# Edge steps of a graph layer: SyncE's one-row fetches given to GpSimd, and GpSimd's first five steps taken from the sort's first groups

## What was changed

- SyncE no longer fetches rows one by one: its list, its registers and its slot are gone. The ring has nine slots instead of eight and one beside it, and the ten steps go to GpSimd like the others.
- The row numbers of the first five steps (`opening_rows`) are loaded during the sort, from the sorted list's part that the sort's first six groups have already made final, and shifted on VectorE there. GpSimd takes these steps' numbers from it.
- GpSimd no longer drains its queue between the sort and the steps, and no longer waits for the others' fence or for the first part of the list; it waits for the list only ahead of its step five.

```diff
+    OPENING = 5
...
+        opening_rows = sb(ctx, "dst_rows_of_the_opening", [PARTS, OPENING * QUAD], i32)
...
+                if i == AHEAD_LOADS:
+                    e.wait_ge(ahead_listed, 16 * (1 + i))
+                    e.dma_start(opening_rows[:, :].rearrange("p (t u) -> p t u", u=1),
+                                slist[AHEAD * PARTS:(AHEAD + OPENING * QUAD) * PARTS, :].rearrange("(t e) u -> e t u", e=PARTS),
+                                allow_slow_non_contiguous=True).then_inc(ahead_listed, 16)
...
-        RING, LOB = 8, 2
+        RING, LOB = 9, 2
...
-        slot = sb(lists, "gathered", [PARTS, RING + 1, QUAD, SLOT], f32)
-        sync_rows = sb(lists, "rows_for_sync", [NSP, STEP_ROWS], i32)
+        slot = sb(lists, "gathered", [PARTS, RING, QUAD, SLOT], f32)
...
         def gpsimd_lists(e):
-            e.drain().then_inc(fences["gpsimd"], 1)
-            e.wait_ge(list_rows_made, 1)
+            e.sem_inc(fences["gpsimd"], 2)
+            e.wait_ge(ahead_rows_made, 3)
...
-                i = q // PERIOD
-                if i < NSP:
-                    share = 2 * CHUNK
-                    r0 = (q % PERIOD // QUADS_PER_CHUNK - 2) * share
-                    if r0 == 0 and i:
-                        e.wait_ge(totalled, i * PERIOD)
-                    for r in range(max(r0, 0), min(r0 + share, STEP_ROWS), CHUNK):
-                        e.load(regs, sync_rows[i:i + 1, r:r + CHUNK])
-                        for m in range(CHUNK):
-                            row = e.snap(regs[m], min_val=0, max_val=N)
-                            p_ = (r + m) % PARTS
-                            e.dma_start(slot[p_:p_ + 1, RING, (r + m) // PARTS, 0:ROW],
-                                        table[bass.ds(row, 1), :]).then_inc(rows_by_sync[i % 2], 16)
...
-                if by_sync(q) or ahead(q):
+                if ahead(q):
                     continue
...
+                if q == OPENING:
+                    e.wait_ge(list_rows_made, 1)
-                if ring_no(q) == FIRST:
+                if q == FIRST:
                     e.wait_ge(lows_taken, 1)
-                if ring_no(q) >= RING:
-                    e.wait_ge(totalled, ring_step(ring_no(q) - RING) + 1)
+                if q >= RING:
+                    e.wait_ge(totalled, q - RING + 1)
...
+                    rows = opening_rows[:, t - AHEAD:t - AHEAD + 1] if q < OPENING else gidx[:, t:t + 1]
                     e.indirect_dma_start(slot[:, r, j, 0:ROW], None, table,
-                                         bass.IndirectOffsetOnAxis(ap=gidx[:, t:t + 1].bitcast(u32), axis=0)).then_inc(gathered[r], 16)
+                                         bass.IndirectOffsetOnAxis(ap=rows.bitcast(u32), axis=0)).then_inc(gathered[r], 16)
...
             gpsimd_sort(e)
-            fence(e, "gpsimd", 3)
             gpsimd_lists(e)
```

More of the change, by code:

```diff
@@ L76, in gnn_program @@
     AHEAD = AHEAD_STEPS * QUAD
+    OPENING = 5
     AHEAD_BLOCKS = -(-((AHEAD_GROUPS * TPG * PARTS + NB * GAP) // PARTS) // PARTS)
     FIRST_ROW = NTS + AHEAD_BLOCKS * PARTS
-    assert AHEAD_GROUPS * TPG <= EW and (AHEAD_GROUPS * TPG * PARTS - NB * (PARTS - 1)) // PARTS >= AHEAD
+    assert AHEAD_GROUPS * TPG <= EW and (AHEAD_GROUPS * TPG * PARTS - NB * (PARTS - 1)) // PARTS >= AHEAD + OPENING * QUAD
     assert AHEAD_EVERY * QUAD == 2 * MAPC and AHEAD_AT * QUAD == MAPC
@@ L925, in vector_sort @@
                     e.tensor_scalar(pcol[:, g % 2, 0:T], prc[:, 1, 0:T], 1.0, None, ALU.add).then_inc(places_split, 1)
-                    for at, cols, loads in ((AHEAD_GROUPS + 5, slice(0, SOON * AHEAD_LOAD), SOON), (AHEAD_GROUPS + 5 + AHEAD_LOADS, slice(SOON * AHEAD_LOAD, AHEAD), AHEAD_LOADS)):
+                    for at, index, loads in ((AHEAD_GROUPS + 5, ahead_index[:, 0:SOON * AHEAD_LOAD], SOON),
+                                             (AHEAD_GROUPS + 5 + AHEAD_LOADS, ahead_index[:, SOON * AHEAD_LOAD:AHEAD], AHEAD_LOADS),
+                                             (AHEAD_GROUPS + 7 + AHEAD_LOADS, opening_rows[:, :], AHEAD_LOADS + 1)):
                         if g == at:
                             e.wait_ge(ahead_listed, 16 * (1 + loads))
-                            e.tensor_scalar(ahead_index[:, cols], ahead_index[:, cols], 8, None, ALU.logical_shift_right).then_inc(ahead_rows_made, 1)
+                            e.tensor_scalar(index, index, 8, None, ALU.logical_shift_right).then_inc(ahead_rows_made, 1)
         def scalar_sort(e):
@@ L1020, in gnn_program @@
         lo = sb(lists, "src_in_block", [PARTS, NTS], f32)
-        RING, LOB = 8, 2
+        RING, LOB = 9, 2
         FIRST = 5
         SCORES = 3
-        PERIOD = 20 * QUADS_PER_CHUNK
         STEP_ROWS = QUAD * PARTS
-        NSP = -(-NT // CHUNK) * QUADS_PER_CHUNK // PERIOD
         score = sb(lists, "scores", [PARTS, SCORES, CHUNK], f32)
         cmax = sb(lists, "chunk_max", [PARTS, NTS // CHUNK], f32)
-        slot = sb(lists, "gathered", [PARTS, RING + 1, QUAD, SLOT], f32)
-        sync_rows = sb(lists, "rows_for_sync", [NSP, STEP_ROWS], i32)
+        slot = sb(lists, "gathered", [PARTS, RING, QUAD, SLOT], f32)
         off = sb(lists, "src_distances", [PARTS, 2, QUAD, PARTS], bf16)
@@ L1040, in gnn_program @@
         lows_b = sums[:, 2 * -(-NTS // PARTS) * PARTS:3 * -(-NTS // PARTS) * PARTS].bitcast(bf16)
-        vi = slot[:, FIRST:RING + 1, :, :].rearrange("p r j s -> p (r j s)")[:, 0:NTS].bitcast(i32)
+        vi = slot[:, FIRST:RING, :, :].rearrange("p r j s -> p (r j s)")[:, 0:NTS].bitcast(i32)
         NR = -(-NTS // PARTS)
@@ L1051, in gnn_program @@
         list_turned, list_out_vector, list_out_scalar, low_kept = sem("list_turned"), sem("list_out_vector"), sem("list_out_scalar"), sem("low_kept")
-        list_rows_made, sync_list_loaded, sync_rows_made = sem("list_rows_made"), sem("list_for_sync_loaded"), sem("rows_for_sync_made")
+        list_rows_made = sem("list_rows_made")
         lows_taken = sem("lows_taken_from_list")
@@ L1074, in sync_lists @@
                         flat[HEAD * PARTS:rw * PARTS, :].rearrange("(k p) e -> p k e", p=PARTS)).then_inc(list_loaded, 16)
-            for i in range(NSP):
-                t = tile_of(i * PERIOD + PERIOD - 1)
-                e.dma_start(sync_rows[i:i + 1, :], slist[t * PARTS:(t + QUAD) * PARTS, :].rearrange("(i s) u -> i (s u)", i=1)).then_inc(sync_list_loaded, 16)
             e.wait_ge(table_stored, TABLE_DMAS)
@@ L1119, in vector_lists @@
             e.tensor_copy(lo[:, :], vi).then_inc(lows_taken, 1)
-            e.wait_ge(sync_list_loaded, 16 * NSP)
-            e.tensor_scalar(sync_rows[:, :], sync_rows[:, :], 8, None, ALU.logical_shift_right).then_inc(sync_rows_made, 1)
             line.did(e.tensor_scalar(part0[:, :], part[:, :], 0.0, None, ALU.add))
@@ L1156, in gnn_program @@
         gathered = [sem(f"gathered_{i}") for i in range(RING)]
-        rows_by_sync = [sem(f"rows_by_sync_{i}") for i in range(2)]
         lows_loaded = [sem(f"src_in_block_rows_loaded_{i}") for i in range(LOB)]
@@ L1168, in gnn_program @@
         leave = {k: sem(f"pass_next_{k}") for k in ENGINES if k != "sync"}
-        pass_sems = [*gathered, *rows_by_sync, *lows_loaded, ahead_loaded, sums_cleared, distances_made, onehots_T_made, query_summed, queried, added_qk, tanh_made,
+        pass_sems = [*gathered, *lows_loaded, ahead_loaded, sums_cleared, distances_made, onehots_T_made, query_summed, queried, added_qk, tanh_made,
                      times_phi, scored, scores_shifted, weighted, totalled, accumulated, row_max, core_max, shift_made, *steps_over.values()]
@@ L1175, in gnn_program @@
         TAIL = 5
[L1177 to L1192, removed]
         def landed_upto(n):
-            return sum(16 * QUAD * (not ahead(ring_step(k))) for k in range(n % RING, n + 1, RING))
+            return sum(16 * QUAD * (not ahead(k)) for k in range(n % RING, n + 1, RING))
         def wait_for_rows(e, q):
-            if by_sync(q):
-                e.wait_ge(rows_by_sync[q // PERIOD % 2], 16 * STEP_ROWS * (q // PERIOD // 2 + 1))
-            elif ahead(q):
+            if ahead(q):
                 e.wait_ge(ahead_loaded, 16 * (q // AHEAD_EVERY + 1))
             else:
-                e.wait_ge(gathered[ring_no(q) % RING], landed_upto(ring_no(q)))
+                e.wait_ge(gathered[q % RING], landed_upto(q))
         def lows_upto(c):
@@ L1237, in in_parts, with sync_steps @@
             more(SURE)
[L1239 to L1242, removed]
+        def sync_steps(e, first, end, limit):
             for q in range(first, min(end, limit), QUADS_PER_CHUNK):
@@ L1252, in sync_steps @@
                 if b >= 0 and ahead(b):
[L1253 to L1256, removed]
-                i = q // PERIOD
-                if i < NSP:
-                    share = 2 * CHUNK
-                    r0 = (q % PERIOD // QUADS_PER_CHUNK - 2) * share
-                    if r0 == 0 and i:
-                        e.wait_ge(totalled, i * PERIOD)
```

(32 more changed lines are left out.)

## What the kernel has to compute

```python
# x (12500, 128) f32; src, dst (412500,) int32
def ref(X, edge_index, Wq, Wk, Wphi, Wy_w, Wy_b, We):
    q = (X @ Wq)[src]
    k = (X @ Wk)[dst]
    e = jnp.tanh(q + k)
    scores = e @ Wphi
    scores = scores - jnp.max(scores)
    exp_scores = jnp.exp(scores)
    denom = jax.ops.segment_sum(exp_scores, src, num_segments=N)
    alpha = exp_scores / (denom[src] + 1e-09)
    vy = (X @ Wy_w + Wy_b)[dst]
    ve = e @ We
    msg = alpha[:, None] * (vy + ve)
    return jax.ops.segment_sum(msg, src, num_segments=N)
out = layernorm(x + ref(x, ...))
```

## Baseline

| what | us |
|---|---|
| median of three runs (6739.27 to 6769.96) | 6757.54 |
| the profiled execution, time | 6756.56 |
| the profiled execution, span | 6754.6 |
| VectorE (DVE) busy | 4190.2 (62%) |
| ScalarE (ACT) busy | 3685.1 (55%) |
| GpSimd (POOL) busy | 3639.6 (54%) |
| TensorE (PE) busy | 3372.8 (50%) |

### One profiled run, no edit

How to read it: one execution, slowest core, us unless ns; L and a number is a source line. 1 busy time by engine, 2 the same in 40 slices (tenths; PEclk the granted TensorE clock), 3 DMA queues, 4 the chain that set the end, 5 groups by cost and what they waited for, 6 DMA issues and landing times. The chain is left out here.

```text
span 6754.6 us, 99556 instructions
## 1 busy us (share of the span) xinstructions
PE 3372.8 (50%) x19357; PEld 2663.1 (39%) x19357; DVE 4190.2 (62%) x9886; ACT 3685.1 (55%) x14197; POOL 3639.6 (54%) x3547
## 2 busy tenths in 40 slices
PE   7799997333534433434434433444444443443446
PEld 6566565333433433333433333333333333333345
DVE  6799998555655645655655655555555555555567
ACT  3799998444544544544544544454454444454456
POOL 1157877555555545554555554555455555555561
PEclk9899999676776766767776676776777767667678
DMA  2111111322322322322222322322222222222234
GB/s 85 47 21 47 49 48 50 93 77 75 87 84 73 89 73 76 89 74 79 85 81 77 85 75 74 89 74 80 86 73 84 86 77 76 77 85 77 77 93 97
DMA packets 343398, 510.96 MB, mean 76 GB/s; under 512 B 120150, under 2 KB 258168, under 8 KB 342530
## 3 DMA queue, kind: packets, MB, share of 16 engines
q0 software_dynamic: 164352, 322.60, 17.4%
q1 hardware_dynamic: 159600, 176.74, 8.4%
q10 hardware_dynamic: 18834, 5.18, 0.4%
HBM read 472.52 MB, written 36.85 MB: 75 GB/s over the span
## 5 line engine op out<-in xcount | busy, mean ns | idle before, releaser
L1284 POOL DMA_INDIRECT gathered<-table,dst_rows x3096 | 2961.9, 957 | 2494.3 <-PE bank L1318 1381.7
L1318 PE MATMUL bank<-gathered,weighted_onehots 128*128 128x193 f32 x6592 | 1807.6, 435 | 2709.2 <-DVE block_sums L1407 2437.4
L1318 PEld LDWEIGHTS bank<-gathered,weighted_onehots 128*128 128x128 f32 x6592 | 1506.0, 256 | 2898.5 <-issue 2491.9
L1329 ACT ACTIVATE gathered<-gathered 128x256 f32<-128x256 f32 x824 | 346.4, 420 | 2487.8 <-DVE gathered L1374 2040.7
L1407 DVE TENSOR_TENSOR block_sums<-block_sums,bank 128x193 f32 x3296 | 1169.2, 355 | 632.1 <-issue 172.5
L1370 DVE TENSOR_REDUCE gathered<-bank 128x128 f32<-128x384 f32 x1648 | 836.7, 550 | 475.6 <-DMA gathered<-rows_gathered_ahead 353.9
L1339 ACT ACTIVATE weighted_onehots<-src_distances,score_less_shift 128x128 f32<-128x128 bf16 x3296 | 1052.2, 390 | 35.9 <-remote 6.5
L1347 ACT ACTIVATE src_distances<-row_to,src_in_block 128x128 bf16<-128x128 f32 x3296 | 1039.5, 386 | 0.0
L1354 DVE TENSOR_SCALAR src_onehots_T<-src_in_block_rows,partition_number_from 128x2048 bf16<-128x2048 bf16 x206 | 157.7, 765 | 1214.6 <-DMA src_in_block_rows<-src_in_block_list 1136.8
L946 ACT ACTIVATE places_past_far<-bank,stat 128x98 bf16<-128x98 f32 x2727 | 889.2, 1221 | 27.8 <-PE bank L971 27.8
L946 ACT ACTIVATION_READ_ACCUMULATOR places_past_far<-bank,stat 128x1 f32 x2727 | 887.8, 1082 | 0.0
(11 more groups left out here) (239 smaller groups left out, 2664.6 us busy)
## 6 DMA issues: line engine op xcount, KB each, us to landing
src_in_block_rows<-src_in_block_list SPq DMA_DIRECT2D x166, 512.0 KB
gathered<-table SPq DMA_DIRECT2D x5120, 0.8 KB
gathered<-table,dst_rows POOLq DMA_INDIRECT x3096
rows_gathered_ahead<-rows_ahead SPq DMA_DIRECT2D x40, 384.0 KB
src_in_block_rows<-src_in_block_list SPq DMA_DIRECT2D x40, 384.0 KB
gathered<-rows_gathered_ahead SPq DMA_DIRECT2D x40, 384.0 KB
table<-in_x SPq DMA_DIRECT2D x4, 1562.5 KB
x_in<-in_x SPq DMA_DIRECT2D x24, 256.0 KB, 2.8
```

Of the source, the lines that this page charges most:

```text
L1284: e.indirect_dma_start(slot[:, r, j, 0:ROW], None, table, bass.IndirectOffsetOnAxis(ap=gidx[:, t:t + 1].bitcast(u32), axis=0)).then_inc(ga ...
L1318: made = e.matmul(SM[q % 2 * 2 + j // 2][:, o:o + SUMS], ohw[:, q % 3, j, :], slot[:, r, j, A:SLOT], start=True, stop=True)
```

## Forecast, written ahead of the run

SyncE's one-row fetches bound the edge steps before, GpSimd's gathers after: 1,177 us start, 5 us list wait, 3,942 us gathers and 115 us end sum to 5,239 us, plus 1% gives 5,285 us; range 5,220 to 5,500 us.

## Measured

New time over old: 0.8735, so faster.

The changed kernel took 5,900.39 us (median of 8 runs, 5,897.17 to 5,901.97); the kernel before took 6,760.8 us (8 runs, 6,720.06 to 6,769.96). The ratio is 0.8735, 95% interval 0.8717 to 0.8752: 860 us less. The forecast of 5,285 us was 615 us too low.

The account below looks back on a forecast made before the run.

Parts of the forecast that it names:

- SyncE set the pace: Edge steps before: 32 one-row fetches per chunk, 30.74 us, delay the next load; VectorE's waits add up to 1,136.8 us.
- GpSimd becomes the limit: Edge steps after: GpSimd's 3,942 us of gathers exceed VectorE's 3,033 us, so GpSimd should limit, some 5 us per step.
- back to back, one costs 1.257 us: GpSimd's gathers in the edge steps: 0.957 us busy plus 0.30 us issue each, 3,942 us for 3,136.
- gathers that wait for no slot: Edge steps: the 0.30 us of issue is that before a gather not waiting for a ring slot.
- Its other terms: Outside the gathers: start near 1,177 us, an estimated 5 us wait for the lists, about 115 us at the end.
- The 115 us: End of the kernel, behind the last gather: about 115 us left, 6,754.6 less 6,640.
- 1%: Added to the sum of 5,239 us for gathers that take longer and slots that come late, giving 5,285 us.
- The opening: Sort to edge steps: GpSimd's idle 15.79 us go; start near 1,177 us, five steps in 25 us, then 5 us waiting.
- The strongest way to a slower kernel: Edge steps: unbroken gathers fill GpSimd's queue, 1.475 plus 0.30 us each, 5,566 us, time 6,863 us; chance of slower 0.03.

## Review

### Why the prediction was wrong, and what of it was right

**The main cause of the gain: SyncE's one-row fetches are gone.** In an edge step GpSimd fetches 512 rows with four gathers, indirect DMAs of 128 rows each, into a slot of a ring. The forecast said that SyncE set the pace, since it issued 32 one-row fetches per chunk ahead of the load that VectorE's one-hots need. That was right. VectorE's wait for this load was 1,136.8 us before and is gone after, and so are 353.9 us in which it waited for rows that SyncE read back for it. With the opening put back as it was and only the fetches given to GpSimd, in a ring of nine slots, the kernel took 5,875.6 us where the kernel before took 6,684.9 us on the same chip: 809 of the 821 us that the whole change gained there. The ninth slot has 4 us of them at most (5,867.9 us with eight, 5,864.1 us with nine). No run kept the fetches and only moved the load ahead of them; that the load's place behind them is how they cost the time is read from the waits.

**GpSimd becomes the limit.** Half right. The gathers set the pace, but not by GpSimd's own time: 329 us of memsets added to GpSimd left the kernel's time as it was, 5,863.9 us. After the change the gathers come at one rate, 1.464 us each while one step in sixteen needs none and 1.457 us each when all need them, and the steps go from 5.49 to 5.84 us with it (5.51 to 5.82 us between two stretches of the same granted clock, 0.73). An engine behind the gathers that set the pace would have kept the time of a step.

**The step that failed: "back to back, one costs 1.257 us".** This took the mean length of one gather, 0.957 us, and the 0.30 us ahead of it, for the cost of 3,136 in a row, 3,942 us. They took 4,586 us, from 1,178.8 us (the first begins) to 5,765.1 us (the last begins), 1.462 us each. The instruction itself was sized rightly (966 ns, 0.30 us ahead), but GpSimd pauses some 2.5 us after twelve, waiting for a slot whose sums are done, and these waits are 627.5 us. So the forecast's condition, gathers that wait for no slot, failed. Its other terms hold: with 4,586 us in place of 3,942 us its sum 1,177 + 5 + 4,586 + 115 is 5,883 us, and with the measured start and end, 1,179 + 4,586 + 131, it is 5,896 us, the span of the trace. The 115 us were counted from 6,640 us, 8 us behind the begin of the last gather before. The "1%" added for long gathers and late slots, 46 us in its sum (0.9%), was for the right thing and a fourteenth of its size.

**What the pause is.** It looks like a ring that is too short, and is not: with eight slots instead of nine the time rose by 4 us only, from 5,864.1 us on that chip. It is not the data: the last packet of each gather is done 1.31 us after the gather's end, at the first place of a run and at the twelfth, and with rows of half the bytes the time stayed at 5,865 us. It is not the number of rows: with 96 instead of 128 per gather the kernel took 5,871.8 us, with 1,721 gathers in 2,500 us against 1,719. And it is not the missing gap between gathers: with a memset of 0.42 us behind every step the time stayed at 5,863.9 us, and the pauses shrank by 283 us for 329 us of memsets. What the pause consists of is seen in the trace: TensorE's word that a slot is free, a semaphore increment, comes 7.8 us behind the (modelled) end of its work in the median of 280 pauses, and ScalarE's increments 1.5 us, where ScalarE's take 8 to 9 ns in the first eight gathers of a run. That is how the limit shows as a wait for TensorE. The reading that fits all of this is that something behind GpSimd passes one gather per 1.45 us, with 96 rows or 128, that GpSimd can run ahead of it by some twelve, and that the increments come late while it catches up. Shown is that the gathers keep their rate where the steps do not, and that neither bytes nor rows nor GpSimd's own time set it. What passes them at this rate, and why the increments of two other engines come late with it, no run here shows; that stays open. A kernel of gathers alone, gathers of more than 128 rows and a longer ring were not tried.

The Trainium skill, in "Perfetto Trace Analysis", section "DMA Instruction — SWDGE (GPSIMD)", says that the profile's end of such an instruction is the moment when its last descriptor is written, not when the data have moved. The trace agrees: 1.31 us lie between the two. For the whole of one such DMA the Trainium skill gives, in "DMA: Bandwidth & Descriptors", section "Anatomy of one DMA — SWDGE (gpsimd) path", a fixed 2.0 us and the bytes at 436 GB/s; an estimate by it is 2.23 us for the 98,304 bytes of a gather, and the trace has 0.95 + 1.31 = 2.26 us. That is the latency of one, and neither it nor the length in the profile tells how many follow each other in a given time.

**The sign that was in the trace of the kernel before.** SyncE's last one-row fetch begins at 6,459.9 us there. Behind it the runs of twelve with their pauses are already to be seen:
```profile
6487.45 0.94 POOL L1284 DMA_INDIRECT gathered<-table,dst_rows  x1 [2.43 <-PE bank L1318]
...
6504.92 0.95 POOL L1284 DMA_INDIRECT gathered<-table,dst_rows  x1 [2.33 <-remote]
...
6522.41 0.94 POOL L1284 DMA_INDIRECT gathered<-table,dst_rows  x1 [2.79 <-remote]
...
6610.33 0.94 POOL L1284 DMA_INDIRECT gathered<-table,dst_rows  x1 [2.61 <-remote]
...
6627.87 0.94 POOL L1284 DMA_INDIRECT gathered<-table,dst_rows  x1 [2.59 <-remote]
```
From 6,487.45 to 6,627.87 us GpSimd began 96 gathers, 140.42/96 = 1.463 us each. At that price the sum of the forecast would have been 1,177 + 5 + 3,136 x 1.463 + 115 = 5,885 us, 15 us from what was measured. The forecast took the price within a run, 1.257 us, instead of that of the whole stretch.

**The opening.** Forecast: a start near 1,177 us and then some 5 us of waiting for the lists, so about 11 us of the 15.79 us idle gained. Measured: the first gather begins at 1,178.8 us, and with the opening put back the kernel takes 11.5 us more. The size was right; the way was not, and that the two agree so closely is in part luck. The timeline of after, at the opening:
```profile
1178.83 0.98 POOL L1251 DMA_INDIRECT gathered<-table,dst_rows_of_the_opening  x1 [2.97 <-issue]
...
1186.48 2.76 POOL L1251 DMA_INDIRECT gathered<-table,dst_rows_of_the_opening  x1 [0.30 <-issue]
...
1195.80 3.21 POOL L1251 DMA_INDIRECT gathered<-table,dst_rows_of_the_opening  x1 [0.30 <-issue]
1199.31 2.33 POOL L1251 DMA_INDIRECT gathered<-table,dst_rows_of_the_opening  x1 [0.30 <-issue]
...
1209.45 0.94 POOL L1251 DMA_INDIRECT gathered<-table,dst_rows  x1 [0.30 <-issue]
```
There is no wait ahead of the first step of the list. Instead three of the twenty gathers are stretched to 2.33 to 3.21 us, and the five steps take 30.6 us instead of 25. Here GpSimd waits for no slot, and twenty gathers take 1.53 us each all the same. Other transfers run beside them at that time (151 GB/s from 1,176 to 1,240 us, 97 GB/s in the steps), so this is no measure of the same limit by itself.

**The strongest way to a slower kernel.** It named gathers that fill GpSimd's own queue, at 1.475 + 0.30 us each, 6,863 us. A slower row of gathers did come, but as pauses and not as longer instructions, and at 1.46 us each in all; whether the two have one cause is not shown. The chances, 0.96 for faster, were well placed; the range of 5,220 to 5,500 us was not, since its top allowed no more than 1.34 us per gather.

### What to carry to other kernels

The length of a DMA instruction in the profile and the gap ahead of it are not its price in a long row; take that from a stretch of some dozens, pauses included, in which nothing else holds the engine, and divide its length by the starts in it: here that gave 1.463 us before the change and 1.462 us after. When an in-order queue that issues many small DMAs also carries a load that the others need, that load waits for all of them: here taking 5,120 of them away was worth 12% of the kernel. And a wait for a free slot is not yet a short ring: change the ring by one and look, before more memory is given to it; here one slot less cost 4 us.

### What the runs showed of the hardware that was not expected

- Indirect gathers from GpSimd came at 1.45 to 1.46 us each over thousands of them, with 128 rows of 768 bytes, with 128 rows of 384 bytes and with 96 rows of 768 bytes (1,719, 1,719 and 1,721 in 2,500 us on one chip), while an instruction lasts 0.94 to 0.97 us in the mean and 0.30 us lie between two within a run.
- In such a row semaphore increments arrive late towards the end of an unbroken run of gathers: ScalarE's from about the tenth gather on, 1.5 us in the median at the twelfth and behind it (8 to 9 ns at the first eight), and TensorE's by 7.8 us behind the modelled end of their matmuls, in the median of the increments that end a pause. VectorE's (11 to 12 ns) and the last packets of the gathers (1.31 us behind the gather's end in the median, at each of the twelve positions) do not.
